# Small-head attentions: projections and attention in one block, and the high and low parts of q and k stored once each

## The diff under test

Projections and attention become one block: each engine does its part of the projections and goes on into its groups without a joint stop. ScalarE makes the high part straight from the matmul's bank (layer 0) or from the rotated tile (layer 2), VectorE the low part; in layer 2 VectorE rotates straight out of the banks. The high and low parts are stored once each, so scratch has 2 strips a head and not 3, and a group's stacks are put together by eight loads and not four. The first four heads of the first sequence are stored ahead of its others, and the stores of the later sequences stand between the first groups. The memset of the q stack moves from VectorE to GpSimd, and SyncE begins to store after the three memsets. The core of the diff:

```diff
+class Projections:
...
+        self.taken = self.s["taken" if self.rope else "split"]
...
+    def tensor(self, pe):
+        s, nc, g, n_form = self.s, self.nc, self.g, len(self.per_b)
+        def wait_taken(n):
+            b, kind = divmod(n, n_form + 1)
+            if kind == n_form:
+                pe.wait_ge(s["evac"].sem, s["evac"].at(b + 1))
+            else:
+                pe.wait_ge(self.taken.sem, self.taken.at(b * n_form + kind + 1))
+        pe.wait_ge(s["late"].sem, s["late"].at(LATE))
+        for b in range(B):
+            for kind, w in enumerate(self.per_b + [self.wv]):
+                n, bank = self.task(b, kind), self.bank(b, kind)
+                if n >= len(self.banks):
+                    wait_taken(n - len(self.banks))
+                if kind < n_form:
+                    mm = nc.tensor.matmul(bank, g.square(w), g.hT[:, cols(b)], start=True, stop=True)
                 else:
                     for t in range(T // P):
                         at = b * T + t * P
-                        mm = nc.tensor.matmul(ps[:, n % 8, t * P:(t + 1) * P], g.hT[:, at:at + P],
-                                              g.square(w), start=True, stop=True)
+                        mm = nc.tensor.matmul(bank[:, t * P:(t + 1) * P], g.hT[:, at:at + P], g.square(w),
+                                              start=True, stop=True)
                 mm.then_inc(s["mm"].sem, 1)
-        @block.scalar
-        def _(act):
-            for n, (b, kind, _) in enumerate(tasks):
-                act.wait_ge(s["mm"].sem, s["mm"].at(n + 1))
-                if kind != "v":
-                    nc.scalar.activation(full[:, slot[kind], cols(b)], ps[:, n % 8], ACT.Copy
-                                         ).then_inc(s["evac"].sem, 1)
+        pe.wait_ge(s["evac"].sem, s["evac"].at(B))
+        pe.wait_ge(self.taken.sem, self.taken.at(B * n_form))
...
+    def scalar(self, act):
+        s, nc, g, parts = self.s, self.nc, self.g, self.parts
+        for b in range(B):
+            for i in range(2):
+                n = 2 * b + i
+                if self.rope:
+                    act.wait_ge(s["full"].sem, s["full"].at(n + 1))
+                    source = self.full[:, n % 2, 0]
                 else:
-                    nc.scalar.activation(
-                        by_part(g.v_tok, parts)[:, b * parts:(b + 1) * parts],
-                        ps[:, n % 8].rearrange("p (t i w) -> p i t w", t=T // P, i=parts), ACT.Copy
-                    ).then_inc(s["evac"].sem, 1)
-        @block.vector
-        def _(dve):
-            step = s["vec"]
-            n = 0
-            def after(ins):
-                nonlocal n
-                n += 1
-                ins.then_inc(step.sem, 1)
-                dve.wait_ge(step.sem, step.at(n))
-            after(nc.vector.memset(stacks[0][:].bitcast(F32), 0.0))
-            if rope:
-                dve.wait_ge(s["dma"].sem, s["dma"].at(16))
-            for b in range(B):
-                for i in range(2):
-                    dve.wait_ge(s["evac"].sem, s["evac"].at(n_task * b + (i + 1) * len(per_b) // 2))
-                    f = full[:, i, cols(b)]
-                    if rope:
-                        f2 = full[:, 2 + i, cols(b)]
-                        after(nc.vector.tensor_tensor(f, f, rope_t[:, 0], ALU.mult))
-                        after(nc.vector.tensor_tensor(f2, f2, rope_t[:, 1], ALU.mult))
-                        after(nc.vector.tensor_tensor(f, f, f2, ALU.add))
-                    after(nc.vector.tensor_copy(hi_r[:, i, cols(b)], f))
-                    nc.vector.tensor_tensor(lo[:, i, cols(b)], f, hi[:, i, cols(b)], ALU.subtract
-                                            ).then_inc(s["split"].sem, 1)
-            g.n_vec = n
-        @block.sync
-        def _(sp):
-            if rope:
-                sp.dma_start(rope_t[:], g.dram["rope"]).then_inc(s["dma"].sem, 16)
-            for b in range(B):
-                for i, (scr, parts) in enumerate(((q_scr, (hi, hi, lo)), (k_scr, (hi, lo, hi)))):
-                    sp.wait_ge(s["split"].sem, s["split"].at(2 * b + i + 1))
-                    for r, part in enumerate(parts):
-                        sp.dma_start(scr[b, :, r * hd:(r + 1) * hd, :], part[:, i, cols(b)]
-                                     ).then_inc(s["store"].sem, 16)
-            sp.wait_ge(s["store"].sem, s["store"].at(16 * 6 * B))
-    s["zeros"].end(2)
-    s["mm"].end(len(tasks))
-    s["evac"].end(len(tasks))
-    s["vec"].end(g.n_vec)
-    s["split"].end(2 * B)
-    s["store"].end(16 * 6 * B)
-    if rope:
-        s["dma"].end(16)
-def small_head_attention(nc, g, stacks, hd, scale, differential=False):
+                    act.wait_ge(s["mm"].sem, s["mm"].at(self.task(b, i) + 1))
+                    source = self.bank(b, i)
+                nc.scalar.activation(self.hi[:, i, cols(b)].bitcast(F32R), source, ACT.Copy).then_inc(s["hi"].sem, 1)
+            act.wait_ge(s["mm"].sem, s["mm"].at(self.task(b, len(self.per_b)) + 1))
+            nc.scalar.activation(
+                by_part(g.v_tok, parts)[:, b * parts:(b + 1) * parts],
+                self.bank(b, len(self.per_b)).rearrange("p (t i w) -> p i t w", t=T // P, i=parts), ACT.Copy
+            ).then_inc(s["evac"].sem, 1)
+    def vector(self, dve):
+        s, v, n_form = self.s, self.nc.vector, len(self.per_b)
+        def low(n):
+            b, i = n // 2, n % 2
+            dve.wait_ge(s["hi"].sem, s["hi"].at(n + 1))
+            source = self.full[:, n % 2, 0] if self.rope else self.bank(b, i)
+            v.tensor_tensor(self.lo[:, i, cols(b)], source, self.hi[:, i, cols(b)], ALU.subtract
+                            ).then_inc(s["split"].sem, 1)
+        def turn(n):
+            b, i = n // 2, n % 2
+            if n >= 2:
+                dve.wait_ge(s["split"].sem, s["split"].at(n - 1))
+            for form in range(2):
+                dve.wait_ge(s["mm"].sem, s["mm"].at(self.task(b, 2 * i + form) + 1))
+                v.tensor_tensor(self.full[:, n % 2, form], self.bank(b, 2 * i + form), self.rope_t[:, form], ALU.mult
+                                ).then_inc(s["taken"].sem, 1)
+            dve.wait_ge(s["taken"].sem, s["taken"].at(2 * n + 2))
+            v.tensor_tensor(self.full[:, n % 2, 0], self.full[:, n % 2, 0], self.full[:, n % 2, 1], ALU.add
+                            ).then_inc(s["full"].sem, 1)
+        if self.rope:
+            dve.wait_ge(s["dma"].sem, s["dma"].at(16))
+        for n in range(2 * B):
+            if self.rope:
+                turn(n)
+                if n:
+                    low(n - 1)
+            else:
+                low(n)
+        if self.rope:
+            low(2 * B - 1)
+    def store(self, sp, b, first, last, name):
+        s, hd = self.s, self.hd
+        for i, scr in enumerate((self.q_scr, self.k_scr)):
+            sp.wait_ge(s["split"].sem, s["split"].at(2 * b + i + 1))
+            for r, part in enumerate((self.hi, self.lo)):
+                sp.dma_start(scr[b, first:last, r * hd:(r + 1) * hd, :], part[first * hd:last * hd, i, cols(b)]
+                             ).then_inc(s[name].sem, 16)
+    STORED = 16 * 4
...
-    q_scr = g.scratch["q"].rearrange("(e r) t -> e r t", r=K1)
-    k_scr = g.scratch["k"].rearrange("(e r) t -> e r t", r=K1)
+    q_scr = g.scratch["q"].rearrange("(e r) t -> e r t", r=2 * hd)
+    k_scr = g.scratch["k"].rearrange("(e r) t -> e r t", r=2 * hd)
...
+        projections.use(full, hi, lo, rope, [sc_ps[:, n // 2, n % 2] for n in range(4)]
+                        + [st_ps[:, n] for n in range(ST_BANKS)] + [o_ps[:]])
...
+            def stored(name):
+                sp.wait_ge(s[name].sem, s[name].at(projections.STORED))
             def step(i, p):
+                now = i * BODY + p if isinstance(i, int) else None
+                if now == -3:
+                    projections.store(sp, 0, 0, 4, "store_first")
+                    projections.store(sp, 0, 4, heads, "store0")
+                    stored("store_first")
+                if now == -2:
+                    stored("store0")
+                if now == 1:
+                    stored("store1")
                 if at := group(i, p, 3):
                     gi, gp, n = at
                     sp.wait_ge(s["st"].sem, s["st"].at(TILES * (n - 3)))
-                    for dst, scr in ((qs, q_scr), (ks, k_scr)):
+                    for dst, scr, rows in ((qs, q_scr, ((0, 0, 2), (2, 0, 1))), (ks, k_scr, ((0, 0, 1), (1, 0, 2)))):
                         src = scr[bass.ds(n * 4, 4)].rearrange("(j h) r t -> h r j t", h=2)
                         for h in range(2):
-                            own = dst[64 * h:64 * h + K1, gp]
-                            sp.dma_start(own.bitcast(F32), src[h]).then_inc(s[f"load{gp}"].sem, 16)
+                            for to, first, size in rows:
+                                row = 64 * h + to * hd
```

(96 more changed lines are left out.)

## What the kernel has to compute

```python
# layer 0
q, k, v = heads(x @ Wq.T), heads(x @ Wk.T), heads(x @ Wv.T)      # 16 heads x 8
s = einsum('bhtd,bhsd->bhts', q, k) / sqrt(8)
e = exp(s - max(s))
out = einsum('bhts,bhsd->bhtd', e, v) / (sum(e) + 1e-8)
x = x + gate * (merge(out) @ Wo.T + bo)

# layer 2
q, k = rope(x @ Wq.T), rope(x @ Wk.T)                            # 16 x 2 heads x 4
attn1, attn2 = attend(q1, k1, v12), attend(q2, k2, v12)          # softmax attentions
a = attn1 - lam * attn2                                          # then RMS norm and @ Wo.T
```

## Baseline

| | before |
|---|---|
| median of 3 runs | 2062.18 us (2061.71 to 2063.32) |
| the profiled execution | 2064.4 us, span 2062.6 us |
| mean granted TensorE clock | 0.923 of full speed |
| busy: TensorE / VectorE / ScalarE / GpSimd | 86% / 64% / 57% / 19% |
| 36 to 67 us (layer 0 projections): TensorE busy, DMA share | 12.78 us, 0.61 |
| 1240 to 1270 us (layer 2, end of projections): TensorE busy, DMA share | 5.99 us, 0.42 |

### One profiled run, no edit

The page is one execution under the profiler, slowest core; times in us unless marked ns, Lnnn a source line. Parts: engine busy times, 40 slices in busy tenths (PEclk is TensorE's granted clock), DMA queues, the critical chain, the costliest instruction groups (busy, mean ns, idle before and its releaser), DMA issues. The chain is left out here.

```text
span 2062.6 us, 31436 instructions
## 1 busy us (share of the span) xinstructions
PE 1781.2 (86%) x9938; PEld 1015.8 (49%) x9938; DVE 1325.7 (64%) x2205; ACT 1175.8 (57%) x2103; POOL 395.1 (19%) x396
## 2 busy tenths in 40 slices
PE   6499978999599999999889884999999868987897
PEld 3133346777266555565567741333333324635675
DVE  3588834666456656664467767888888635525676
ACT  3277767777255555555554451777777854254443
POOL 1000004343032223333133320000000000002333
PEclk8699988999699999999899995999999988897998
DMA  3311011210100000000021113000000000000320
GB/s 126 131 34 33 25 32 55 80 61 21 44 5 4 5 2 5 4 2 2 24 99 64 69 41 108 21 17 18 19 17 20 6 0 1 1 0 23 106 76 41
DMA packets 43402, 74.42 MB, mean 36 GB/s; under 512 B 9040, under 2 KB 25096, under 8 KB 39688
## 3 DMA queue, kind: packets, MB, share of 16 engines
q1 hardware_dynamic: 43296, 73.06, 10.8%
HBM read 58.13 MB, written 13.85 MB: 35 GB/s over the span
## 5 line engine op out<-in xcount | busy, mean ns | idle before, releaser
L547 ACT ACTIVATE probs<-scoresT 128x512 f32<-128x512 f32 x768 | 416.6, 595 | 193.6 <-PE scoresT L643 186.3
L571 DVE TENSOR_REDUCE neg_max<-scores 128x2 f32<-128x1024 f32 x384 | 459.6, 1223 | 98.3 <-PE scores L631 97.0
L1073 PE MATMUL up_ps<-h_parts,w_up_parts 128*128 128x512 f32 x1200 | 321.9, 422 | 40.2 <-POOL w_down_parts L1271 31.8
L1073 PEld LDWEIGHTS up_ps<-h_parts,w_up_parts 128*128 128x128 f32 x1200 | 243.0, 205 | 106.0 <-issue 39.6
L1209 DVE TENSOR_TENSOR hidden_parts<-hidden,hidden_parts 128x512 fp32r<-128x512 f32 x232 | 191.1, 844 | 79.4 <-ACT hidden_parts L1130 74.7
L643 PE MATMUL scoresT<-q_stack,k_stack 64*128 64x512 f32 x768 | 194.5, 503 | 39.4 <-ACT probs L547 38.3
L631 PE MATMUL scores<-k_stack,q_stack 62*128 62x512 f32 x768 | 167.4, 453 | 60.0 <-DMA k_stack<-scratch_k 39.2
L1081 PE MATMUL down_ps<-hidden_parts,w_down_parts 128*128 128x512 f32 x792 | 206.9, 404 | 4.4 <-DVE hidden_parts L1209 4.1
L654 PE MATMUL values<-probs,v_group 128*32 128x512 f32 x1536 | 206.4, 610 | 0.4 <-ACT probs L547 0.4
L643 PEld LDWEIGHTS scoresT<-q_stack,k_stack 64*128 64x128 f32 x768 | 72.8, 186 | 254.8 <-ACT probs L547 236.4
L1611 DVE CUSTOM_DVE_ANT_0 biased<-scores,alibi 128x128 bf16<-128x128 f32 (+3 forms) x256 | 114.7, 485 | 117.1 <-PE scores L1716 117.1
(11 more groups left out here) (243 smaller groups left out, 2521.8 us busy)
## 6 DMA issues: line engine op xcount, KB each, us to landing
weights_of<-scratch_comb SPq DMA_DIRECT2D x25, 1024.0 KB, 4.8
scratch_q<-hi SPq DMA_DIRECT2D x16, 256.0 KB
scratch_k<-hi SPq DMA_DIRECT2D x16, 256.0 KB
q_stack<-scratch_q SPq DMA_DIRECT2D x32, 96.0 KB
k_stack<-scratch_k SPq DMA_DIRECT2D x32, 96.0 KB
q_stack<-max_parts SPq DMA_DIRECT2D x192, 4.0 KB
q_stack<-scratch_q SPq DMA_DIRECT2D x64, 48.0 KB
k_stack<-scratch_k SPq DMA_DIRECT2D x64, 48.0 KB
```

The source lines that it names most:

```text
L547: nc.scalar.activation(probs[:, kt, j], st_ps[:, (TILES * gp + t) % ST_BANKS], ACT.Exp, scale=scale).then_inc(s["exp"].sem, 1)
L571: nc.vector.tensor_reduce(neg_max[:, gp % 2].rearrange("p (h c) -> p h c", h=2)[:, :, u], sc_ps[:, ring_slot(p, name)], X, ALU.max, negate ...
L1073: mm = nc.tensor.matmul(up_ps[:, n % 4], wup[:, q, w_part, k, t * P:(t + 1) * P], hp[:, h_part, cols(c)], start=w_part + h_part == 0, stop ...
```

## On the chip

The kernel now needs 1.1% less time.

| | before | after |
|---|---|---|
| median | 2062.75 us (6 runs, 2053.85 to 2064.50) | 2038.12 us (6 runs, 2032.67 to 2047.38) |
| ratio of the times | | 0.9889, 95% interval 0.9861 to 0.9917 |
| the profiled execution | 2064.4 us, span 2062.6 | 2035.41 us, span 2033.6 |
| mean granted TensorE clock | 0.923 | 0.928 |

By the medians the kernel is 24.6 us (1.2%) faster. Both traces, cut at the same seven events, show where. "Start" runs from the first projection matmul to the first scores matmul (layer 0) or to VectorE's first maximum (layer 2); "groups" from there to the first transpose after the attention.

The account below looks back on a forecast made before the run. The prediction took the kernel, where the change acts, to wait for a detour through DRAM. Savings of 13 us in the first attention and 11 in the second, minus 1, gave 23 us: 2039 us, between 2033 and 2047.

Parts of the forecast that it names:

- The path in layer 0: First small-head attention: memsets, eight stores, eight loads, about 2.5 us landing, then scores at 57 to 58; 13 us saved.
- the issue of the eight stores: First attention's start: eight stores at an estimated 0.35 to 0.6 us each, from near 47.7 to near 51.5.
- The memsets: First attention's start: GpSimd memsets from 38.88 take 3.51, 3.51 and about 1.75 us, so stores start near 47.7.
- The path in layer 2: Second attention: VectorE finishes all projections in order, no transfer left behind; first maximum 1250 instead of 1261.1, 11 us saved.
- a rotated and split tile: Second attention, VectorE: one of five operations dropped for each tile, 3.25 us a tile become about 2.85.
- Later groups: Each later group: four more loads at 0.31 us, 5.0 us of issues with row transfers, hidden in some 12 us.
- The prediction's way to a slower kernel: Extra issues ahead of row transfers: 1.24 us in each of 48 groups, 60 us, ending at 2098; slower: chance 0.03.
- The 1 us allowed for the stores between the first groups: Stores of later batches between the first groups may cost 1 us, subtracted from the saving.

## Review

### Why the prediction was right

The kernel took 2038.12 us where 2039 was predicted (range 2033 to 2047), 24.6 us less than before. The main cause is that the first group of each small-head attention no longer waits for all q and k of four sequences to be written to DRAM before its first load. With all stores, and the wait for them, put back ahead of the first load and everything else as changed, the kernel took 2057.38 us: 19.3 of the 24.6 us were gone.

- **The path in layer 0** was named rightly: memsets on GpSimd, then eight stores, then eight loads, then scores. The prediction put the gain at 13 us; it was 10.6 (31.7 us from first projection to first scores, now 21.2). Issuing the stores that stand ahead of the first load took 6.1 us instead of 18.2, the wait for their landing 0.1 instead of 3.3; against that the first store went out 2.4 us later than before, and the scores came 2.2 us later after the first load, now the first of eight and not of four. The mis-sized term is the issue of the eight stores, 3.8 us in the prediction and 6.1 measured. It put the smaller ones, of four heads, at 0.35 us and the others at 0.6; they took 0.60 to 0.81 and 0.77 to 0.82. The memsets were sized well: the first store went out 8.7 us after the first projection (8.8 predicted), 0.03 us after the third memset. In one run with the stores freed from the memsets the first store and the first load went out 5.3 and 5.1 us earlier and the start fell from 21.2 to 14.9 us, so the wait that the change added ahead of the stores costs about 5 us.
- **The path in layer 2**: the prediction said that VectorE, in its own order, does all projections before its first maximum, and that nothing would be left to wait for behind them. Both hold: idle time before the first maximum fell from 8.32 to 0.68 us. It sized a rotated and split tile at 2.85 us instead of 3.25; it took 2.65 (21.2 us for eight, 4.8 less than before and not 3.2), and VectorE began 0.8 us sooner after the first projection, which the prediction left out. The gain was 13.2 us instead of 11. When VectorE got the cast of the high part back in layer 2, its first maximum came 4.0 us later.
- **The two errors cancel**: 13 and 11 us foreseen, 10.6 and 13.2 measured, 23.8 us together. The hit on the total is closer than its terms deserve, and closer than single executions agree: those of the changed kernel lie between 2032.67 and 2047.38 us.
- **Later groups**: the eight loads were said to hide in a group of 12 us. In layer 2 the 32 groups took 405.9 us against 406.2, and with four loads again 405.9. The prediction's way to a slower kernel, 1.24 us a group on the path of the row transfers, would show as 40 us there: it does not exist. Layer 0's groups took 209.8 us in the changed kernel's trace against 207.8, with a lower granted clock in two stretches (0.89 and 0.87 against 0.99 and 0.97); other kernels with the same early loads took 207.3 to 208.4. The 1 us allowed for the stores between the first groups can't be told from that spread.
- **What did not matter**: storing a third less. With three strips and four loads the kernel took 2040.41 us, within the spread of the changed kernel, and layer 0's start grew by 1.6 us, layer 2's by 0.3. Nor did the smaller first stores gain: with the first sequence stored whole, layer 0's start was 19.2 us, not longer.
- **What the other 5 us are**: with all stores ahead of the first load layer 2 still started 4.6 us sooner than before, layer 0 not at all. That is VectorE's shorter chain: its last low part ended 30.4 us after the first projection before the change and 25.1 us in that run, and eight loads instead of four took back 1.1 us of it. The total's own gain, 5.2 us, is 1.3 us more than the two starts give, which is within the spread.

The Trainium skill, "DMA: Bandwidth & Descriptors", section "Anatomy of one DMA — SWDGE (gpsimd) path", says of transfers that GpSimd issues that each has a fixed cost of about 2 us, most of it until the write into the target memory is confirmed. The stores here are issued by SyncE, and their traces agree in kind: from the end of the last store's issue to the first load that waits for it 2.1 to 3.3 us pass (3.3 us in layer 0 before the change, 2.1 us in layer 2 with all stores ahead of the first load). Other stores were in flight, so no run here separates the fixed part.

### What to carry to other kernels

Where data goes out to DRAM only to come back in another layout, the price is the first consumer's wait: store what the first group needs, load it, and let the remaining stores run between the groups. Read the start-up path row by row (memset, store issues, landing, load issues), for each link that is taken away uncovers the next, here the memsets in layer 0, ahead of which no store went out, and VectorE's own projections in layer 2. Cutting bytes or transfers that are off that path was worth little here: 1.6 and 0.3 us in the two layers for a third of all stored bytes, with the eight loads that it asks for counted in.

### What the runs showed of the hardware

- The issue of a store on SyncE's queue did not shrink with its size. In layer 0's start a store of 32 partitions of 2 KB took 0.60 to 0.81 us and one of 96 took 0.77 to 0.82; in layer 2's, 16 partitions took 0.61 to 0.70 and 112 took 0.82 to 0.86. Stores of all 128 took 0.54 to 1.06 us in the kernel before, with a median near 0.61, and 0.58 to 0.69 in layer 0's start with the first sequence stored whole. Nor did a load's shrink by much: in layer 0's start a load of 32 or 64 KB took 0.34 to 0.39 us (1.37 to 1.54 us for four), one of 96 KB before the change 0.37 to 0.39 us. A transfer cut in two costs nearly two issues.
- Code that no kernel of this study changes took 934.5 to 943.9 us in one stretch, with TensorE busy for 852.9 us and a granted clock of 0.95 in the shortest, and 860.0 us and 0.94 in the longest. That is why single totals of these kernels differ by several microseconds, and why the experiments are read by their starts.
